# Last head pair of an attention and expert layer in two token halves, all experts in sparse blocks

## The edit

The last three heads are written out as 24 chunks instead of phases: the 8 chunks of head 29, then chunks 0 to 3 of heads 30 and 31, then chunks 4 to 7 of both. The last pair's projections, values and output tiles follow in two halves of four tiles. The first half's row norm, residual, layer norm, logits and transposes are placed between the attention chunks of the second half. Each half routes on its own into its own region of HBM, in 8 fixed blocks (one per expert) and 7 that a table assigns: 30 blocks in all, and no dense product. The 8 biases are loaded once into SBUF for all partitions. Blocks are loaded four ahead, not three, and the result is written over the block's sum. GpSimd no longer adds dense results; it splits experts 3 to 7 of the walk, DVE 0 to 2. The output weights of the last pair get buffers of their own.

The constants, as a diff:

```diff
 KVN = TILES - 1
 FIRST = 4
 PEELED = HEADS - 2
-REGION = TOKENS
-DENSE = 2
-ENDING = TILES - 1
-SPARSE = ENDING - DENSE
-JOBS = DENSE * EXPERTS
-BLOCKS = TOP_K * SPARSE + EXPERTS - 1
+WALK = [2, 0, 1, 3, 7, 6, 4, 5]
 FIXED = EXPERTS
+BLOCKS = TOP_K * TILES // 2 + EXPERTS - 1
 MOVED = BLOCKS - FIXED
-TAIL = JOBS + BLOCKS
-BLANK = 3
+REGION = TOKENS // 2
+PART = REGION * EXPERTS + (MOVED + 1) * P
+BLANK = 4
...
+UNITS = [(HEADS - 3, s) for s in range(TILES)] + [
+    (h, s) for k in range(2) for h in (PEELED, PEELED + 1) for s in range(4 * k, 4 * k + 4)]
+PROJ = [(h, k, what) for k in range(2) for h in (PEELED, PEELED + 1) for what in "qkg"]
+OUTS = [("before", t) for t in range(4)] + [
+    ("last", 0), ("last", 1), ("before", 4), ("last", 2), ("last", 3), ("before", 5), ("before", 6), ("before", 7),
+    ("last", 4), ("last", 5), ("last", 6), ("last", 7)]
...
```

More of the change, by code:

```diff
@@ L129, in layer @@
         raw = [sb(f"raw{j}", [P, HC, WCOLS]) for j in range(2)]
[L130 to L136, removed]
+        bias = at("bias", spare, [P, EXPERTS, HID])
+        kv31 = [at(f"kv31_{j}", spare + 16 * K + K // 2 * j, [P, HD]) for j in range(2)]
+        before_me = at("before_me", spare + 19 * K, [P, P])
+        grid = at("grid", spare + 19 * K + K // 2, [1, EXPERTS, EXPERTS])
+        xT = [at("xT0", cursor[0], [P, HC, P]), at("xT1", spare + 17 * K, [P, HC, P])]
         sqacc = sb("sqacc", [P, TOKENS])
@@ L307, in phase @@
                     need(sp, w_lo[j], g.pair(HC, HC))
[L308 to L313, removed]
+                    sp.dma_start(raw[j][:, :, :], weights[g.times(1, 2)]).then_inc(raw_in[j], 16)
                     if g.reg is not None:
@@ L378, in _ @@
[L378 to L390, removed]
-                        sp.dma_start(out[t * P:(t + 1) * P, :], xs[:, t, :]).then_inc(out_sent, 16)
@@ L627, in _, with decayed_k @@
                 phase(Phase(FIRST + 1, r))
-            for g in range(PEELED, HEADS + 2):
-                phase(Phase(g))
+            def decayed_k(u):
+                h, s = UNITS[u]
+                if s == 0:
+                    act.wait_ge(cst_in[h % 2], 16 * (LOADS + (1 if h >= PEELED else 0)))
+                act.wait_ge(t_done, UNIT0 + u + 1)
+                nc.scalar.activation(kn_sb[:, :], ps_t[:, 0:HD], ACT.Copy,
+                                     scale=cst[h % 2][:, KD:KD + 1]).then_inc(kn_ready, 1)
@@ L645, in turned, with normalise @@
+            def normalise(t):
+                if t % 4 == 0:
+                    act.wait_ge(norm_ready, t // 4 + 1)
+                nc.scalar.activation(yacc[:, t, :], xs[:, t, :], ACT.Identity, bias=negm[:, t:t + 1],
+                                     scale=rstd[:, t:t + 1]).then_inc(xn_ready, 1)
             def turned(t):
                 act.wait_ge(xt_done, TILES + t + 1)
-                if t < DENSE:
-                    act.wait_ge(bl_ready, t + 1)
+                if t == 0:
+                    act.wait_ge(rms_done, 1)
@@ new lines, in _ @@
+            for u in range(TILES, 2 * TILES):
+                decayed_k(u)
+                if u == 8:
+                    squares(1)
+                elif u == 9:
+                    gated_hi(1)
+                elif u == 11:
+                    projected(6)
+                elif u == 12:
+                    squares(2)
+                elif u == 13:
+                    gated_hi(2)
+                    values(4)
+                    projected(7)
+                elif u == 15:
+                    projected(8)
@@ L894, in x2, with rms, scale @@
+            def rms(k):
+                dve.wait_ge(rms_done, k + 1)
+                nc.vector.tensor_scalar(var[:, 4 * k:4 * k + 4], ps_turn[k][:, 0:8:2], 1.0 / (HEADS * HD), EPS,
+                                        ALU.mult, ALU.add).then_inc(var_ready, 1)
+            def scale(k):
+                cols = slice(4 * k, 4 * k + 4)
+                inverse_root(cols, 3 + 2 * k, rs)
+                link(nc.vector.tensor_scalar(rs[:, cols], rs[:, cols], 0.5, None, ALU.mult))
             def x2(t):
-                dve.wait_ge(y_added, TILES * (HEADS // 2 - 1) + t + 1)
+                dve.wait_ge(y_added, out_number("last", t))
@@ L971, in add_bias @@
[L971 to L982 removed]
+                link(nc.vector.tensor_scalar(sel[:, 4 * k:4 * k + 4, :], rank[:, :, :], TOP_K - 0.5, None, ALU.is_lt))
@@ new lines, in choose, with place @@
+                for i in range(3):
+                    link(nc.vector.tensor_tensor(cum[:, k, i + 1, :], cum[:, k, i, :], sel[:, 4 * k + i, :], ALU.add))
+                nc.vector.tensor_tensor(cum[:, k, 4, :], cum[:, k, 3, :], sel[:, 4 * k + 3, :],
+                                        ALU.add).then_inc(sel_ready, 1)
+            def place(k):
+                tiles = slice(4 * k, 4 * k + 4)
+                dve.wait_ge(place_done, k + 1)
+                at_slot = ps_route[k][:, PLACE:PLACE + 4 * EXPERTS]
+                link(nc.vector.tensor_tensor(slot[:, :, :], at_slot.rearrange("p (a b) -> p a b", a=4),
+                                             sel[:, tiles, :], ALU.mult))
+                link(nc.vector.tensor_reduce(total[:, :], slot[:, :, :], AX_X, ALU.add))
+                link(nc.vector.tensor_reduce(idx[:, tiles, 1], slot[:, :, :], AX_X, ALU.max))
+                nc.vector.tensor_tensor(idx[:, tiles, 0], total[:, :], idx[:, tiles, 1], ALU.subtract).then_inc(idx_ready, 1)
@@ L1087, in _ @@
-            add_tail(EXPERTS - 1)
+                for i in range(TOP_K):
+                    m = (TOP_K * t + i) % 4 if t < 4 else TOP_K * (t - 4) + i
+                    nc.vector.tensor_tensor(xs[:, t, :], xs[:, t, :], landed[m], ALU.add).then_inc(combined, 1)
+                    if i + 1 < TOP_K:
+                        dve.wait_ge(combined, TOP_K * t + i + 1)
+            for u in range(TILES):
+                mask(u)
+                if u == 0:
+                    gated(-1)
+                elif u == 1:
+                    gated_lo(-1)
+                elif u == 4:
+                    gated(0)
+                elif u == 5:
+                    gated_lo(0)
+                if u < KVN:
+                    state(u)
+                if 1 <= u <= HC:
+                    w_lo_chunk(1, u - 1, HC * LOADS + u)
+                elif u > HC:
+                    last_lo(u - HC - 1)
@@ new lines, in _ @@
+            for u in range(TILES, 2 * TILES):
+                mask(u)
+                if 9 <= u <= 12:
+                    add_out("before", u - 9)
+                if u == 8:
+                    gated(1)
+                elif u == 9:
+                    gated_lo(1)
+                elif u == 12:
+                    gated(2)
+                elif u == 13:
+                    gated_lo(2)
+                state(u)
+                if u == 8:
+                    last_lo(HC - 1)
+            dve.wait_ge(small_in, 3 * 16)
@@ new lines, in _ @@
+            for k in range(2):
+                link(nc.vector.tensor_copy(cum[:, k, 0, :], rc[:, START + EXPERTS * k:START + EXPERTS * (k + 1)]))
+            mask(16)
[13 more added lines that the diff above has]
+            x2(1)
@@ new lines, in pieces @@
+            def pieces(n0, n1):
+                for n in range(n0, n1):
+                    b, c = n // HC, n % HC
+                    h, th, what = PROJ[b]
+                    j = h % 2
+                    if b in (0, 3):
+                        pe.wait_ge(w_lo[j], HC * LOADS + c + 1)
+                    if c == 0:
+                        pe.wait_ge(proj_ready, PROJ0 + b - 1)
+                    if b == 10 and c == 0:
+                        pe.wait_ge(y_added, out_number("last", 3))
+                    w = slice(COL[what], COL[what] + HD)
+                    x0 = slice(th * HALF, (th + 1) * HALF)
+                    last = three(ps_proj[b % 2][:, :], (wh[j][:, c, w], wl[j][:, c, w]),
+                                 (xh[:, c, x0], xl[:, c, x0]), c == 0, c == HC - 1)
+                    if c == HC - 1:
+                        last.then_inc(proj_done, 1)
@@ new lines, in values @@
+            def values(t):
+                tile = slice(t * P, (t + 1) * P)
+                if t == 0:
+                    pe.wait_ge(w_lo[0], HC * (LOADS + 1))
+                    pe.wait_ge(y_added, OUT0)
+                elif t <= 3:
+                    pe.wait_ge(v_ready, V0TH + t)
+                else:
+                    pe.wait_ge(y_added, out_number("before", {4: 3, 5: 3, 6: 3, 7: 4}[t]))
+                    if t in (5, 6):
+                        pe.wait_ge(v_ready, V0TH + t)
+                for c in range(HC):
+                    w = slice(V0, V0 + 2 * HD)
+                    last = three(ps_vo[:, 0:2 * HD], (xh[:, c, tile], xl[:, c, tile]),
+                                 (wh[0][:, c, w], wl[0][:, c, w]), c == 0, c == HC - 1)
+                last.then_inc(v_done, 1)
@@ L1239, in out_tile @@
                 for m in range(2):
```

(64 more changed lines are left out.)

894 lines of the change are left out of this document (371 added, 523 removed).

## What the kernel has to compute

```python
x = L0_attn_hidden_states                       # (1, 1024, 512)
x = x + attn(_layernorm(x), qkv_w, out_w, gate_w, norm_w)
x = x + ffn(_layernorm(x), W_gate, b_gate, W_e, b_e)

def attn(hidden_states, qkv_w, out_w, gate_w, norm_w):
    qkv = jax.nn.silu(hidden_states @ qkv_w.T)  # 32 heads, q k v of 128 each
    ...
    def step(kv, blk):                          # along the tokens, in blocks
        cq, ck, cv = blk
        scores = jnp.einsum('bhnd,bhmd->bhnm', cq, ck) * diag_decay
        intra = jnp.einsum('bhnm,bhmd->bhnd', scores, cv)
        inter = jnp.einsum('bhnd,bhde->bhne', cq * q_decay, kv)
        kv_next = kv * block_decay + jnp.einsum('bhnd,bhne->bhde', ck * k_decay, cv)
        return (kv_next, intra + inter)
    ...
    xf = xf * jax.lax.rsqrt(jnp.mean(xf * xf, axis=-1, keepdims=True) + EPS)  # over all heads
    gate = jax.nn.sigmoid(hidden_states @ gate_w.T)
    return gate * (norm_w * xf) @ out_w.T

def ffn(x, W_gate, b_gate, W_e, b_e):           # W_e (8, 512, 512)
    logits = x @ W_gate + b_gate
    _, top_idx = jax.lax.top_k(logits, 2)
    y_all = jax.nn.relu(jnp.einsum('bsd,edh->bseh', x, W_e) + b_e)
    return jnp.take_along_axis(y_all, top_idx[..., None], axis=2).mean(axis=2)
```

## The kernel as it stood

| engine | busy us | share of the span |
|---|---|---|
| PE (matmul) | 1297.7 | 96% |
| PEld (weight load) | 1125.5 | 83% |
| DVE | 536.9 | 40% |
| ACT | 467.1 | 35% |
| POOL | 249.8 | 18% |

### One profiled run, no edit

One profiled execution on the slowest core, in us unless ns is written; L12 is line 12 of the kernel. 1 busy time (PEld: TensorE's weight loads), 2 busy tenths in 40 slices (PEclk: granted clock), 3 DMA queues, 4 the chain that ended last, 5 costly groups with the idle time before them and its releaser, 6 DMA issues.

```text
span 1353.2 us, 21352 instructions
## 1 busy us (share of the span) xinstructions
PE 1297.7 (96%) x7514; PEld 1125.5 (83%) x7514; DVE 536.9 (40%) x1124; ACT 467.1 (35%) x963; POOL 249.8 (18%) x190
## 2 busy tenths in 40 slices
PE   5999999999999999999999999999999999787887
PEld 4898888888888889898989888888888888675666
DVE  6233333333334332424333333333333335866335
ACT  3333333333333333332333333333333333433322
POOL 3111111111111111111111111111111111246003
PEclk9999999999999999999999999999999999888999
DMA  5111111111111111111111111111111101412556
GB/s 190 39 44 44 66 67 66 66 66 66 64 42 43 54 61 66 66 66 66 66 66 66 66 66 66 66 66 66 66 66 66 35 21 63 182 60 80 185 179 210
DMA packets 26127, 103.11 MB, mean 76 GB/s; under 512 B 3536, under 2 KB 8272, under 8 KB 20688
## 3 DMA queue, kind: packets, MB, share of 16 engines
q1 hardware_dynamic: 24496, 97.45, 20.1%
q0 software_dynamic: 1600, 5.24, 1.1%
HBM read 93.50 MB, written 29.62 MB: 91 GB/s over the span
## 4 chain that ended last, share of the span: by engine, by line
PE 88%; DVE 4%; DMA 3%; issue 1%; ACT 1%; SPq 1%; POOL 1%; DVEq 0%; ACTq 0%; POOLq 0%
PE ps_proj L1094 14%; PE ps_proj L1096 13%; PE ps_proj L1095 13%; PE ps_vo L1096 9%; PE ps_vo L1094 9%; PE ps_vo L1095 9%; PE ps_o L1177 4%; PE ps_s L1129 4%; PE ps_o L1182 4%; PE ps_kv L1172 4%; PE ps_t L1127 2%; DMA xblk<-sorted_rows 2%; DVE gt L978 1%; DVE xs L897 1%; DMA xs<-x 1%
## 5 line engine op out<-in xcount | busy, mean ns | idle before, releaser
L1094 PE MATMUL ps_proj<-xl,wh 128*128 128x512 f32 x768 | 324.3, 422 | 1.9 <-DVE xl L777 1.9
L1096 PE MATMUL ps_proj<-xh,wl 128*128 128x512 f32 x768 | 302.9, 394 | 0.0
L1095 PE MATMUL ps_proj<-xh,wh 128*128 128x512 f32 x768 | 300.4, 391 | 0.0
L562 ACT ACTIVATE kn<-ps_t,cst 128x128 f32<-128x128 f32 x252 | 92.4, 367 | 515.1 <-PE ps_t L1127 515.1
L828 DVE TENSOR_TENSOR pm<-ps_s,cst 128x128 f32<-128x128 f32 x252 | 73.5, 292 | 372.4 <-PE ps_s L1129 372.4
L426 POOL TENSOR_TENSOR sqacc<-sqacc,sq 128x512 f32<-128x512 f32 x64 | 82.5, 1290 | 535.3 <-ACT sq L546 535.3
L1096 PEld LDWEIGHTS ps_proj<-xh,wl 128*128 128x128 f32 x768 | 144.5, 188 | 34.0
L438 POOL TENSOR_TENSOR qdT<-qT,cst 128x512 f32<-128x512 f32 x64 | 97.4, 1522 | 403.6 <-ACT qT L594 216.5
L1094 PEld LDWEIGHTS ps_proj<-xl,wh 128*128 128x128 f32 x768 | 145.6, 190 | 24.1 <-DVE xl L777 2.8
L1095 PEld LDWEIGHTS ps_proj<-xh,wh 128*128 128x128 f32 x768 | 145.8, 190 | 22.8
L846 DVE SCALAR_TENSOR_TENSOR kv<-kv,cst,ps_kv 128x128 f32<-128x128 f32 x192 | 66.6, 347 | 222.4 <-PE ps_kv L1172 222.2
(11 more groups left out here) (182 smaller groups left out, 2048.5 us busy)
## 6 DMA issues: line engine op xcount, KB each, us to landing
raw<-weights SPq DMA_DIRECT2D x32, 1280.0 KB, 5.7
sorted_rows<-blank SPq DMA_DIRECT2D x26, 768.0 KB, 7.0
er<-experts SPq DMA_DIRECT2D x7, 1024.0 KB, 6.8
yacc<-b_exp SPq DMA_DIRECT2D x22, 256.0 KB, 3.5
xblk<-sorted_rows SPq DMA_DIRECT2D x17, 256.0 KB, 3.3
cst<-head_consts SPq DMA_DIRECT2D x32, 129.5 KB, 2.1
spare_bias<-b_exp SPq DMA_DIRECT2D x11, 256.0 KB, 3.9
sorted_rows<-sq SPq DMA_DIRECT2D x9, 256.0 KB, 3.9
```

Of the source, the lines that this page charges most:

```text
L562: nc.scalar.activation(kn[:, :], pst[:, 0:HD], ACT.Copy, scale=cst[prev][:, KD:KD + 1]).then_inc(kn_ready, 1)
L1094: nc.tensor.matmul(ps, stat[0], mov[1], start=first, stop=False)
L1095: nc.tensor.matmul(ps, stat[0], mov[0], start=False, stop=False)
L1096: return nc.tensor.matmul(ps, stat[1], mov[0], start=False, stop=last)
```

## On the chip

The edit cost 1.1% of the run time.

The changed kernel took 1366.84 us (median of 4 runs, 1365.85 to 1368.84) against 1352.8 us for the kernel before beside it. The ratio is 1.0106, 95% interval 1.0087 to 1.0125: about 14 us slower, where 9 us faster was forecast, and above the range of 1325 to 1364 us. The profiled execution has a span of 1364.1 us.

What follows compares the result with a forecast made beforehand. PE was taken as gapless until the last attention, then a chain through all engines: 1161 + 50 + 96 + 8 + 27 = 1342, with slower matmuls 1344 us, range 1325 to 1364.

Steps and rivals of the forecast that it cites:

- the 30 blocks: Expert products after attention: 30 remain of 41, at 3.2 us per block, 96 us in all.
- the late second scatter: Second half's scatter, eight issues landing in 4.4 us, comes about 8 us late for block 15; blocks end near 1316.
- a free block: One block times one expert: twelve matmuls of 0.22 us, 2.6 us; expected 3.2 us per block.
- the pause: TensorE's gap before the first product; some slower matmuls after it move the sum from 1342 to 1344 us.
- the stretch of splits, norms and routing: Between attention's end and the first product: DVE and ACT work estimated at 50 us, first product near 1211.
- The bare end: After the last block, no longer covered by eight dense products: bias, relu, store, gathers, sums and output, together 27 us.
- Attention, the stretch behind it and the end: Three terms of the sum: attention ending near 1161 us, then 50 us to the first product, and 27 us at the end.
- the slow blocks of before: In the kernel before, 17 sparse blocks with bias loads took 75 us, 4.4 each; those loads were to be removed.
- The way named for a slower end: DVE's first-half work holds up attention chunks and half the blocks stay at 4.4 us: near 1364; slower had chance 0.26.

## Afterwards

### Why the forecast of a faster kernel was wrong

**The main cause.** The change put the four transposes of the second half between the first expert blocks, and their copies on ScalarE behind the relu of a block. In the traces each engine goes through its list in the order written, and the four transposes share one PSUM bank. So TensorE, having finished a product and turned the rows of the block after next, stood at the next transpose until those rows had been rounded on ScalarE and subtracted on VectorE, the product had been biased on VectorE and halved on ScalarE, and the previous transpose had been copied out: 5.5, 3.25 and 3.25 us, 12.0 in all. The first is the longest because a split of an expert, 2.2 us of ScalarE, also stood ahead of the copy. Behind each wait, at once or 2 us later, the matmuls of the products started 0.43 us apart instead of 0.23, and the granted clock was 0.78 to 0.79 over that stretch. With the transposes one block earlier and the copies ahead of the relu, and everything else as changed, the kernel took 1345.5 us instead of 1366.8. These 21 us are more than the 14 by which the change was slower, and without them it is 8 us faster than the kernel before (ratio 0.9924, 0.9895 to 0.9954).

**The step that failed.** The forecast gave the 30 blocks 96 us and 8 for the late second scatter, 104 together; they took 133. It took the pace of a free block for all of them, and left out what the second half does between them. Its waits are 12.0 us. Its four transposes and four groups of logits, about 0.45 and 0.8 us of TensorE each at the full clock, and the placing, 2 us, are 7 us that no term held. The lower clock is most of the rest. Five products ran at it, wholly or in part: the first one, the three behind the waits and the one behind the second scatter took 4.4 to 5.2 us and not 2.8, which is 9 us in all, where the forecast allowed 2 for the pause. With idle matmuls in the three waits, which kept the clock up while the copies came as late, the stretch of the blocks was 5 to 8 us shorter. The split between clock and waits is no finer than that.

**What held.** A free block was to take 3.2 us; over the last thirteen, where TensorE has no other work, it was 3.28. The first product was forecast for 1211 us and came at 1209: attention ended 5 us later, and the stretch of splits, norms and routing behind it was 43 us and not 50. The late second scatter was to cost 8 us and cost 4.9. The bare end was to cost 27 us and took 22, because the last store landed in 2.0 us and not 4.7 and the last gather in 4.6 and not 6.7. Attention, the stretch behind it and the end came out 7 us shorter together than forecast.

**The biases.** The forecast put the slow blocks of before, 4.4 us each, down to the bias loads. That was the wrong reason for the right pace. With the bias loads put back alone the kernel took 1365.5 us, as fast as the change; with loads three ahead instead of four it took 1373.6, and with both 1378.0, at 3.9 us a block. Of the two the look-ahead counts more; 0.5 us of the old 4.4 stays without a cause.

**The way named for a slower end.** The forecast feared that VectorE's work for the first half would hold up the last attention chunks and that half the blocks would keep the old pace, which would give 1364 us. That the time came close to this is chance, as the mechanism was another: attention ended 5 us late, and the steady blocks ran at 3.28 us. It was the first seven blocks that were slow, for the order of the second half's work.

**What the change was worth.** The order hid a gain. With the transposes earlier, the routing of the second half earlier but behind POOL's splits, and the first blocks' copies ahead of the splits, the same work took 1334.3 us, a ratio of 0.9846 (0.9824 to 0.9868) to the kernel before. From 1181 us to the first product TensorE has little but the transposes of two blocks; these 27 us were shortened by some 4 us only, as scattering, loading and splitting fill them on other engines. Idle matmuls there brought nothing.

### What to carry to other kernels

When side work is laid between the steps of a pipeline, follow its own loop through all engines: a transpose, its copy and the next transpose into the same bank are one round trip, and if the copy stands behind the end of the current step on its engine, the next step cannot start before that end. In this kernel that cost three waits of 3 to 5.5 us. Put the copy ahead of the step's last operation and the transposes one step early. A pace read from a free stretch holds only where nothing else is in the queue, and here part of each wait was paid again at the lower clock behind it.

### What was not expected of the hardware

- TensorE went to the lower clock after waits as short as 3.25 us: matmuls of a product 0.43 us apart where they had been 0.23, and a granted clock of 0.78 and 0.79 over two windows of 20 us with three such places. A second trace of the same kernel has 0.83 and 0.91 there; idle matmuls in the same waits gave 1.00.
- A comparison on VectorE with both inputs in SBUF took 2.98 us instead of 0.42 and ended within 0.3 us of POOL's split of an expert beside it; behind that split it took 0.42. The Trainium skill ("GPSIMD Engine Reference", section "1. Specifications") says that GpSimd shares its SBUF interfaces with VectorE and that they contend when VectorE has two SBUF inputs; these two rows agree.
- Of the loads of a block's rows that went out beside the gathers of the first half, most took 2.6 to 3.6 us, as elsewhere, but single ones 5.5 us in the changed kernel and up to 7.1 us in the later orders. They hardly stopped TensorE in the changed kernel, and what would be gained by moving the gathers was not tried.
